# Eight idle matmuls among the first projection products of a two-layer cross-attention kernel

## The diff under test

Behind each of the first four products of TensorE's list (K's output chunk 0 with both context chunks, K's output chunk 1 with the first, and Q of the first query tile), two matmuls of zeros are put in, eight in all. They are 128x128 by 128x512 in bf16, and they write into the bank that `KSb` of step (0, 0) takes later, the first real user of that bank.

```diff
@@ -1330,9 +1330,13 @@
             keep_clock(17, 'XT', 0, 0)
             xt(0, 0)
             k(0, 0, 0)
+            keep_clock(2, 'KSb', 0, 0)
             k(0, 0, 1)
+            keep_clock(2, 'KSb', 0, 0)
             k(0, 1, 0)
+            keep_clock(2, 'KSb', 0, 0)
             q(0, 0)
+            keep_clock(2, 'KSb', 0, 0)
             k(0, 1, 1)
             xt(0, 1)
             ksel_(0, 0)
```

## The computation

```python
def reference(x, ctx_1024, g_xattn, g_ffn, ...):
    x = x + tanh(g_xattn[0]) * _L0_xattn_ref(_layernorm(x), ctx_1024, Wq, Wkv, Wc)
    x = x + tanh(g_ffn[0])   * _L0_ffn_ref(_layernorm(x), w1, w2)      # quantised weights and activations, gelu
    x = x + tanh(g_xattn[1]) * _L1_xattn_ref(_layernorm(x), ctx_1024, ctx_1024, Wq, bq, Wk, bk, Wv, bv, Wo, bo)
    x = x + tanh(g_ffn[1])   * _L1_ffn_ref(_layernorm(x), W1, b1, A1, B1, R1, W2, b2, A2, B2, R2)  # 3 experts, rank 8
    return x

def _L0_xattn_ref(query, key_value, Wq, Wkv, Wc):        # 16 heads of 16 columns
    q = query @ Wq
    k, v = split(key_value @ Wkv)
    probs = softmax(einsum('bhsd,bhtd->bhst', q * hd ** -0.5, k))
    return einsum('bhst,bhtd->bhsd', probs, v) @ Wc
```

## Baseline

| | before |
|---|---|
| time, median of 2 runs | 140.65 us (138.26 to 143.04) |
| time of the profiled execution | 138.31 us |
| span in its profile, slowest core (core 7) | 136.7 us (all cores: 135.3 to 136.7) |
| TensorE matmuls busy | 125.0 us (91%), 1303 of them |
| VectorE (DVE) busy | 89.9 us (66%) |
| ScalarE (ACT) busy | 74.0 us (54%) |
| GpSimd (POOL) busy | 27.5 us (20%) |
| chain that ended last, by engine | PE 79%, DVE 7%, DMA 5%, issue 5% |
| matmuls of zeros, line 1066 | 39 recorded, 11.9 us |

### One profiled run, no edit

One profiled execution on the slowest core, in us unless ns is written; L12 is line 12 of the kernel. 1 busy time (PEld: TensorE's weight loads), 2 busy tenths in 40 slices (PEclk: granted clock), 3 DMA queues, 4 the chain that ended last, 5 costly groups with the idle time before them and its releaser, 6 DMA issues.

```text
span 136.7 us, 4053 instructions; the slowest of 8 cores (135.3 to 136.7 us)
## 1 busy us (share of the span) xinstructions
PE 125.0 (91%) x1303; PEld 88.5 (65%) x1303; DVE 89.9 (66%) x193; ACT 74.0 (54%) x126; POOL 27.5 (20%) x40
## 2 busy tenths in 40 slices
PE   4959999999989979988989998998999999999991
PEld 1325776768576746664553575686757879979980
DVE  4335899985875786847898989769777423316041
ACT  1412827769956569951579545546556772312310
POOL 7410000000029547213110216930000100000000
PEclk9999999999999999999999999999999999999999
DMA  3999999300000025260000000000000000000011
GB/s 66 184 365 283 143 329 309 78 8 5 0 5 0 5 67 240 88 223 2 5 0 0 0 10 0 0 5 0 5 2 5 0 5 0 0 0 5 0 38 38
DMA packets 6130, 8.61 MB, mean 63 GB/s; under 512 B 1792, under 2 KB 4224, under 8 KB 5856
## 3 DMA queue, kind: packets, MB, share of 16 engines
q1 hardware_dynamic: 5536, 7.74, 20.3%
q10 hardware_dynamic: 576, 0.62, 1.7%
HBM read 8.10 MB, written 0.26 MB: 61 GB/s over the span
## 4 chain that ended last, share of the span: by engine, by line
PE 79%; DVE 7%; DMA 5%; issue 5%; POOL 1%; ACTq 0%; DVEq 0%; POOLq 0%
PE PS L1169 10%; PE PS L1186 10%; PE PS L1151 8%; PE PS L1104 6%; PE PS L1315 6%; PE PS L1074 5%; PE PS L1294 5%; DMA wk_s<-wk 5%; PE PS L1089 4%; PE PS L1066 3%; PE PS L1123 3%; PE PS L1138 3%; DVE mneg L742 2%; PE PS L1213 2%; PE PS L1276 2%
## 5 line engine op out<-in xcount | busy, mean ns | idle before, releaser
L742 DVE TENSOR_REDUCE mneg<-PS 128x2 f32<-128x1024 f32 x32 | 38.3, 1219 | 5.8 <-PE PS L1151 5.8
L481 ACT ACTIVATE prob<-PS 128x1024 f32<-128x1024 f32 x32 | 32.1, 1023 | 12.0 <-PE PS L1169 11.3
L1169 PEld LDWEIGHTS PS<-QS,KS 64*128 64x128 f32 x256 | 17.0, 186 | 5.7 <-issue 4.8
L1169 PE MATMUL PS<-QS,KS 64*128 64x128 f32 x256 | 19.7, 277 | 0.4 <-DVE QS L750 0.2
L1186 PE MATMUL PS<-prob,VS 128*32 128x128 f32 x512 | 17.1, 275 | 0.8 <-issue 0.5
L1151 PE MATMUL PS<-KS,QS 64*128 64x512 f32 x64 | 15.1, 472 | 1.0 <-issue 0.4
L1186 PEld LDWEIGHTS PS<-prob,VS 128*32 128x32 f32 x512 | 13.3, 109 | 2.7 <-issue 2.1
L1066 PE MATMUL PS<-idle 128*128 128x512 bf16 x39 | 11.9, 420 | 1.9 <-DVE idle L654 1.9
L333 POOL TENSOR_TENSOR rs<-rs,mhalf 128x1 f32<-128x1 f32 x8 | 4.4, 548 | 44.3 <-DVE rs L688 44.3
L1151 PEld LDWEIGHTS PS<-KS,QS 64*128 64x128 f32 x64 | 6.3, 184 | 6.3 <-issue 5.6
L1074 PE MATMUL PS<-ctxT_s,wk_s 128*128 128x512 f32 x16 | 8.0, 610 | 1.6 <-DMA wk_s<-wk 1.6
(11 more groups left out here) (130 smaller groups left out, 189.2 us busy)
## 6 DMA issues: line engine op xcount, KB each, us to landing
w1f<-ffn_w SPq DMA_DIRECT2D x2, 1024.0 KB, 8.6
w2f<-ffn_w SPq DMA_DIRECT2D x2, 1024.0 KB, 11.4
ctxT_s<-ctxT SPq DMA_DIRECT2D x2, 256.0 KB, 7.1
wv_s<-wv SPq DMA_DIRECT2D x2, 256.0 KB, 12.0
wo_s<-wo SPq DMA_DIRECT2D x2, 256.0 KB, 13.2
BRf<-ranks_out SPq DMA_DIRECT2D x1, 480.0 KB, 12.4
X<-x SPq DMA_DIRECT2D x1, 256.0 KB, 3.5
wk_s<-wk ACTq DMA_DIRECT2D x1, 256.0 KB, 7.3
```

What stands on the lines that cost most here:

```text
L481: A.activation(prob[:, n % 4, :, :, :].rearrange("p e k t -> p (e k t)"), PS[:, b:b + 2, :].rearrange("p e c -> p (e c)"), ACT.Exp, scale= ...
L742: V.tensor_reduce(mneg[:, t, u // 2, r:r + 65:64], PS[:, b:b + 2, :], AX.X, ALU.max, negate=True).then_inc(done["mx"], 1)
L1169: last = mm(PS[:, bank("S2", L, t, u) + e, tile * P:(tile + 1) * P], KS[L][rows, u, tile * P:(tile + 1) * P], QS[rows, t, u, :], start=Tru ...
```

## On the chip

The kernel now needs 1.1% more time.

The kernel after took 140.42 us, the median of 12 runs (139.46 to 145.15); the kernel before, run beside it, 143.04 us (137.96 to 151.56, 11 runs). The medians over all launches can't be compared, since in part of them a core at a lower granted clock set the time (in the profile taken with this comparison, cores 1 and 7 stood at 0.50 from 98 to 107 us, far behind the place of the change); taken from the others alone, the ratio is 1.0113, 95% interval 1.0078 to 1.0149. The others have their medians at 138.4 us before and 139.9 us after; by the ratio the change costs 1.6 us (0.0113 x 138.4; 1.1 to 2.1). A second comparison of the same two kernels gave 1.0104 (1.0074 to 1.0134). The change makes the kernel about 1.1% slower.

The account below looks back on a forecast made before the run. TensorE alone was taken to set the pace where the change acts, with nothing removed: 140.65 + 1.7 us for eight idle matmuls = about 142.3 us. The prediction was given as 142.2 us, range 139.6 to 144.4.

Parts of the forecast that it names:

- the base, 140.65 us: Whole kernel: the time before the change, 140.65 us, to which 1.7 us was added; the two runs before lie 4.8 us apart.
- its sum, 140.0 us: Whole kernel: the profiled execution of 138.31 us would go to 140.0 us with the change.
- the case without a slowdown: Front: late DMAs or a falling clock in unprofiled runs would use the idle matmuls as cover; time near 140.3 us.
- 0.21 us for an idle matmul, 1.7 us for eight: Front, TensorE: ten weight loads took 2.11 us, so one idle matmul takes 0.21 us and eight cost 1.7 us.
- At most 2.2 us, from 0.54 us for a pair: Front, TensorE's chain: a pair between real products stands with 0.54 us, drain included; four pairs cost at most 2.2 us.
- A late front is handed through undiminished: Front to last down products: core 7 starts 1.3 us after core 3 and ends 1.5 us later, so delay reaches the end.
- Idle matmuls as cover for loads that land late: Front: a core whose DMAs land late would use the idle matmuls as cover; time would stay near 140.3 us.
- Nothing for the idle matmuls to lift: Front: K products already take 592 ns on cores 3 and 7, so there is no low clock to lift.
- The load of wk on the path: Front, slowest core: the chain of waits runs through the load of wk until the first projection product at 9.07 us.

## Looking back

### Why the prediction was right in the cost and wrong in the base

**Main cause.** TensorE's list is the longest chain of the kernel, and the eight idle matmuls were put on it behind the wait for wk. A pair takes 0.43 us between two products, four pairs 1.72 us, and the kernel became 1.6 us slower (ratio 1.0113, interval 1.0078 to 1.0149, of 138.4 us; 1.0104 in a second comparison). Twice as many lengthened the spans of the cores by 3.1 us, twice the 1.55 us of the change. With the eight cut to 64 columns the kernel took 1.0014 of the time before (0.9985 to 1.0043); with eight of full width where TensorE waits 0.83 us for GpSimd, 1.0054 (1.0029 to 1.0078).

**The step that failed: the base, 140.65 us, in 140.65 + 1.7 = 142.3 us.** The prediction took the median of the two runs before as its base. They were 138.26 and 143.04 us, and the number between them is no time at which the kernel runs: of 37 launches of the kernel before that were timed with the change and the experiments, 25 took 137.9 to 139.3 us and none between 139.3 and 142.5 us. The launches that the ratio is taken from have their median at 138.4 us before and at 139.9 us after. From that base the forecast of 142.2 us would be 3.8 us of slowdown, more than twice the 1.6 measured. The profiled execution had shown the right base, since it took 138.31 us with a granted clock of 0.997 or more on every core; the prediction even wrote its sum, 140.0 us, and then gave the other. Its last line says 142.2 us where its sum says 142.3, and it puts the case without a slowdown at 140.3 us where its base was 140.65; no step of it accounts for either. That the measured times, 140.42 us over all 12 runs and 139.9 us over the launches of the ratio, lie inside the range of 139.6 to 144.4 us is owed to the width that the spread of the two runs gave it. The range was centred 2.1 us too high (142.0 against 139.9).

**0.21 us for an idle matmul, 1.7 us for eight.** Right in size. It was read from ten weight loads in a row, 2.11 us from the start of the first to the end of the last. That holds nine distances and one load of 0.10 to 0.15 us, so 0.22 us for a distance; the division by ten was off by little. The chain after shows 0.43 us for a pair. The Trainium skill, page "TensorE: Matmul & The Clock Gate", section "Back-to-back issue gap", states two things for full clock: N / 2.4 + 2.5 ns between the starts of matmuls by themselves, and about 131 ns for 512 columns in a sustained stream. Estimates from these for the eight are 1.73 us (215.8 ns each) by the first and 1.05 us by the second. The trace agrees with the first, with 0.43 us for two, and shows nothing of the second.

**At most 2.2 us, from 0.54 us for a pair.** Too high. Where a product follows at once, a pair is 0.43 us. The prediction counted the 0.54 us with the drain of the last matmul in it, the time from its last column to its end.

**A late front is handed through undiminished.** Right from head spreading on, and there only. From there to the last down product the cores took 119.6 to 120.0 us before and 119.5 to 119.7 after. The prediction showed it by two cores (core 7 1.3 us later than core 3 at K, 1.5 us later at the end), and that choice of cores was lucky: core 5 started its K products 0.35 us before core 3 (7.45 against 7.80) and its last down product came 0.9 us after that of core 3 (132.9 against 132.0). From the first K product to head spreading the cores took 4.64 to 4.71 us where the loads had landed (cores 2, 3, 4 and 7) and 4.93 to 5.74 us on the four others, of which core 1 waited 0.46 us and core 5 0.86 us for the second half of the context behind its first K product.

In the profile taken after with the first comparison this stretch took 1.72 to 1.73 us more on the first four, but 1.43 on core 6, 1.44 on core 0 and 1.01 on core 1, on which no wait was left. On core 5 the wait stayed, with the first pair in it (K products behind the first, before and then after):

```profile
9.33 1.96 PE L1074 MATMUL PS<-ctxT_s,wk_s 128*128 128x512 f32 x4 [0.86 <-DMA ctxT_s<-ctxT]
...
9.65 1.10 PE L1074 MATMUL PS<-ctxT_s,wk_s 128*128 128x512 f32 x2 [0.98 <-DMA ctxT_s<-ctxT]
```

From there to head spreading core 5 took 3.86 us before (9.33 to 13.19) and 5.15 after (9.65 to 14.80), 1.29 us more, which is three pairs and not four. In the mean of the cores head spreading came 1.57 us later (14.70 against 13.12 us), with the K products started at the same 8.1 us, and the spans of all launches compared grew by 1.55 us. So what is missing from 1.72 us is missing already at head spreading.

**Idle matmuls as cover for loads that land late.** The prediction named this as the strongest way to no slowdown. It happened in part: 0.3 to 0.7 us of 1.72 on cores 0, 1 and 6, and one pair of four on core 5; in the mean of the cores 0.15 us of 1.72 were missing at head spreading. It could not cancel the slowdown, since the other cores had no such wait.

**Nothing for the idle matmuls to lift.** Right in the front, where they stand. The K products took 592 ns before and after, and the clock line was full in the profile before and in that of the second comparison. No link of the chain in the front got shorter.

**The load of wk on the path.** True of core 7 before and in the second comparison after (waits of 1.6 and 1.4 us), but not of every core. In the first comparison after, core 3 had no wait for wk at all: 17 idle matmuls took 6.48 us and K followed behind the transposes, at 8.40 us. It doesn't alter the price, as the change acts behind either.

### What to carry to other kernels

An idle matmul is free only while it stands in a wait of TensorE; behind the wait, on TensorE's chain, it costs its columns in full, here 0.43 us for two of 512, and it can only pay where the rows show real products at the lower clock, which in this front none did. To price an insertion, take the distance between starts in a row of the same instruction, not a link of the chain that ends in a drain. And before adding to "the time before", look whether the runs behind it agree: of 138.26 and 143.04 us the one that matches the profiled execution is the base, not the middle.

### What the runs showed of the hardware that was not expected

The opening row of 17 idle matmuls does not take a fixed time: on different cores and executions it took from 5.10 to 6.78 us. In the profile before, core 7 has its first weight loads 0.43 us apart until 4.39 us and the last ten in 2.11 us; on core 4 they stay 0.43 us apart until 7.80 us. The granted clock reads 1.00 in these stretches, so the rise shows in the distances alone. The Trainium skill, same page, section "What's actually happening", says that the number of slow matmuls at the start varies from run to run of one kernel; the spread of 1.7 us agrees.

Two idle matmuls of 64 columns between products take 0.06 us, yet the product behind them takes 0.08 us longer, as if its weight load had lost its cover; with 256 or 512 columns ahead of it, it does not.

Sixteen more matmuls, whether of 512 or of 256 columns, raised the time above the slowest core's span from 1.6 us to between 2.3 and 3.2 us in all eight runs; eight more, in the front or in the middle, left it at 1.5 to 1.6 us. The spans begin with each core's own first instruction, so this time lies outside what the profile records. The two instruction queues carried 12 and 6 packets in the profile of every kernel, so the profiles show no more fetching of instructions either. Which step of the launch it belongs to was not tried and stays open.
